# A graph layer's attention: GpSimd makes the units' shifts, TensorE turns them 12 steps after the fold

**Profiler page.** How to read it: one execution, slowest core, us unless ns; L and a number is a source line. 1 busy time by engine, 2 the same in 40 slices (tenths; PEclk the granted TensorE clock), 3 DMA queues, 4 the chain that set the end, 5 groups by cost and what they waited for, 6 DMA issues and landing times. The chain is left out here.

```text
span 3161.1 us, 41116 instructions
## 1 busy us (share of the span) xinstructions
PE 3052.2 (97%) x14012; PEld 2509.6 (79%) x14012; DVE 2611.4 (83%) x4511; ACT 1165.0 (37%) x1498; POOL 787.0 (25%) x715
## 2 busy tenths in 40 slices
PE   7999999988999999799999999999999999999998
PEld 6888888866888888677778888888888788878886
DVE  5777777756777777688989999999999998788886
ACT  2111111121111111233345556556556644465554
POOL 1256666543565555400000000100000000000000
PEclk9999999999999999999999999999999999999999
DMA  8943333243444444555655344356245424223331
GB/s 301 383 101 60 71 59 59 59 121 75 96 84 94 89 84 99 141 163 176 180 158 143 100 128 127 101 133 163 78 116 150 124 70 125 74 85 98 107 107 52
DMA packets 179005, 374.13 MB, mean 118 GB/s; under 512 B 79735, under 2 KB 81007, under 8 KB 178884
## 3 DMA queue, kind: packets, MB, share of 16 engines
q1 hardware_dynamic: 98484, 290.51, 31.3%
q0 software_dynamic: 74624, 64.77, 10.8%
q10 hardware_dynamic: 5776, 17.30, 1.6%
HBM read 281.65 MB, written 90.81 MB: 118 GB/s over the span
## 5 line engine op out<-in xcount | busy, mean ns | idle before, releaser
L1561 PE MATMUL G_acc<-values,whole_plain 125*125 125x257 f32 x5000 | 1099.3, 382 | 25.0 <-ACT xT_plain L1406 14.3
L1561 PEld LDWEIGHTS G_acc<-values,whole_plain 125*125 125x125 f32 x5000 | 938.2, 188 | 176.3 <-issue 16.8
L371 POOL DMA_INDIRECT counts<-E_twins_now,E_cells_now x392 | 654.9, 1671 | 308.0 <-DMA counts<-E_twins_now,E_cells_now 154.2
L1400 ACT ACTIVATE whole_plain<-whole_plain,G_asrc_slope 125x750 f32<-125x750 f32 (+1 forms) x400 | 377.7, 946 | 424.6 <-DVE whole_plain L1492 423.7
L1492 DVE SCALAR_TENSOR_TENSOR whole_plain<-whole_plain,G_asrc_most 125x750 f32<-125x750 f32 (+1 forms) x400 | 414.0, 1035 | 48.1 <-PE G_acc L1561 46.9
L1372 POOL DMA_DIRECT2D gat<-xT_plain x100 | 53.4, 535 | 1045.4 <-ACT xT_plain L1416 996.1
L264 PE MATMUL V_v_ps<-whole,xT_space 128*125 128x512 f32 x1200 | 285.9, 400 | 15.7 <-DVE xT_space L292 7.9
L264 PE MATMUL Q_q_ps<-whole,xT_space 128*125 128x512 f32 x1200 | 288.3, 399 | 9.2 <-DVE xT_space L292 9.2
L1030 DVE SCALAR_TENSOR_TENSOR N_least<-xT_plain,asrc_all,N_least 125x750 f32<-125x750 bf16 (+1 forms) x292 | 293.6, 1006 | 0.0
L264 PE MATMUL K_k_ps<-whole,xT_space 128*125 128x512 f32 x1200 | 287.4, 398 | 3.2 <-PEq L489 3.2
L264 PE MATMUL Q_mix_ps<-Q_mixer,xT_space 128*125 128x512 f32 x1200 | 284.6, 396 | 4.7 <-DVE xT_space L292 4.7
(11 more groups left out here) (191 smaller groups left out, 3185.5 us busy)
## 6 DMA issues: line engine op xcount, KB each, us to landing
whole_plain<-counts SPq DMA_DIRECT2D x222, 328.1 KB
counts<-K_zeros POOLq DMA_DIRECT2D x50, 763.5 KB, 9.4
whole_plain<-counts SPq DMA_DIRECT2D x68, 382.8 KB
xT_whole<-xnT SPq DMA_DIRECT2D x50, 500.0 KB, 3.6
E_row<-edge_keys ACTq DMA_DIRECT2D x25, 512.0 KB, 3.7
xnT<-xT_whole SPq DMA_DIRECT2D x25, 500.0 KB, 4.2
V_xT_other<-xnT SPq DMA_DIRECT2D x25, 500.0 KB, 4.0
gat<-xT_plain POOLq DMA_DIRECT2D x100, 125.0 KB, 2.4
```

The lines of the kernel that those rows point to most:

```text
L371: nc.gpsimd.indirect_dma_start(out=counts_cells, out_offset=bass.IndirectOffsetOnAxis(ap=self.cells_now[:, slot, c:c + 1], axis=0), in_=se ...
L1400: nc.scalar.activation(here, here, ACT.Exp, bias=asrc_slope[:, u % H, j:j + 1]).then_inc(exp_ready, 1)
L1561: m = nc.tensor.matmul(acc[0:T, t, 0:CW], weight[:, k % RING, t * T:(t + 1) * T], values[:, u % H, j, :], start=(j == 0), stop=(j == NT - 1))
```

**Starting point.**

| | before |
|---|---|
| time, median of 3 runs | 3161.47 us (3161.31 to 3163.38) |
| the profiled execution: time, span | 3162.93 us, 3161.1 us |
| TensorE matmul busy | 3052.2 us (97%) |
| VectorE busy | 2611.4 us (83%) |
| ScalarE busy | 1165.0 us (37%) |
| GpSimd busy | 787.0 us (25%) |
| granted TensorE clock, mean | 0.987 |
| the attention's matmuls (line 1561) | 1099.3 us busy, 25.0 us idle before them |
| TensorE busy, 2100 to 2400 us | 290.55 us |

**Reference program.**

```python
xp = (x @ W).reshape(N, H, C)                  # N=3125, H=4, C=256
a_src = jnp.einsum('nhc,hc->nh', xp, att_src)
a_dst = jnp.einsum('nhc,hc->nh', xp, att_dst)
e = jax.nn.leaky_relu(a_src[src] + a_dst[dst], 0.2)
m = jax.ops.segment_max(e, dst, num_segments=N)
ee = jnp.exp(e - m[dst])
z = jax.ops.segment_sum(ee, dst, num_segments=N)
out = jax.ops.segment_sum(xp[src] * (ee / z[dst])[:, :, None], dst, num_segments=N)
out = jax.nn.relu(out.reshape(N, H * C) + bias)
```

**Change tried.** The shifts of units 2 to 15 are computed by GpSimd, in seven operations with waits between them, instead of four on VectorE. TensorE turns them 12 steps after `fold_at` instead of 8, and ScalarE copies them at 14 instead of 10. `fold_at` of a pair's second unit moves from 11 to 17 steps after the first's, and with it all that hangs on it. On GpSimd an even unit's iteration broadcasts the odd unit's rows ahead of the store of sums instead of after it. Units 0 and 1 still go by VectorE's `shift`.

```diff
@@ -1051,6 +1051,23 @@
                                      tr[0:T, 0:len(tiles) * T].rearrange("p (t s) -> p t s", s=T),
                                      AX.X, ALU.min).then_inc(self.floor_ready, 1)
 
+    def shift_by_pool(self, pool, chain, u):
+        nc, n = self.nc, group(u)
+        dst = self.adst_all[:, GROUP_AT[u // H]:GROUP_AT[u // H] + n, u % H]
+        raised, top = self.raised[:, 0:n], self.top[:, 0:n]
+        pool.wait_ge(self.floor_ready, 2 * u + 2)
+        pool.wait_ge(self.shifts_turned, u)
+        chain.step(nc.gpsimd.tensor_tensor(raised, dst, self.floor[:, 0:n], ALU.subtract))
+        chain.settle()
+        chain.step(nc.gpsimd.tensor_scalar(top, raised, 0.0, 1.0 - SLOPE, ALU.max, ALU.mult))
+        chain.step(nc.gpsimd.tensor_scalar(raised, raised, SLOPE, None, ALU.mult))
+        chain.step(nc.gpsimd.tensor_scalar(self.shifts[:, n:2 * n], dst, SLOPE, None, ALU.mult))
+        chain.settle()
+        chain.step(nc.gpsimd.tensor_tensor(top, top, raised, ALU.add))
+        chain.settle()
+        nc.gpsimd.tensor_tensor(self.shifts[:, 0:n], dst, top, ALU.subtract).then_inc(self.shifts_ready, 1)
+        nc.gpsimd.tensor_tensor(self.shifts[:, n:2 * n], self.shifts[:, n:2 * n], top, ALU.subtract).then_inc(self.shifts_ready, 1)
+
     def shift(self, dve, chain, u):
         nc, n = self.nc, group(u)
         dst = self.adst_all[:, GROUP_AT[u // H]:GROUP_AT[u // H] + n, u % H]
@@ -1329,7 +1346,7 @@
 
     def fold_at(u):
 
-        return 2 * NT * (u // 2) - LEAD + 11 * (u % 2)
+        return 2 * NT * (u // 2) - LEAD + 17 * (u % 2)
 
     TWO_HEADS = STEPS - 2 * NT + 4
     FIRST_ROWS = min(s for s, (at, _, _) in enumerate(staged) if at >= TWO_HEADS + 12)
@@ -1372,6 +1389,8 @@
                     pool.dma_start(a["gat_dram"][(at + t) * T:(at + t + 1) * T, h * C:(h + 1) * C],
                                    sums[:, t, 0:C]).then_inc(gat_stored, 16)
 
+            chain = Chain(pool, link)
+
             def broadcast(u):
                 nearest.store(pool, u)
                 if u >= 2:
@@ -1382,12 +1401,14 @@
                 if u == UN - 2:
                     pool.wait_ge(multiplied, TWO_HEADS)
                     fed.constants(pool)
+                if u % 2 == 0 and u:
+                    broadcast(u + 1)
                 if u >= 1:
                     store(u - 1)
                 if u % 2 and u + 2 < UN:
+                    nearest.shift_by_pool(pool, chain, u + 1)
                     broadcast(u + 1)
-                elif u % 2 == 0 and u:
-                    broadcast(u + 1)
+                    nearest.shift_by_pool(pool, chain, u + 2)
             store(UN - 1)
             pool.wait_ge(gat_stored, 16 * banks_before(UN))
 
@@ -1459,7 +1480,7 @@
                 if u >= 1 and 8 <= j < 8 + group(u - 1):
                     scale(u - 1, j - 8)
                 for v in range(2, UN):
-                    if k == fold_at(v) + 10:
+                    if k == fold_at(v) + 14:
                         nearest.copy_shifts(act, tr, v)
                 if k == TWO_HEADS + 17:
                     fed.rows_high(act, 0)
@@ -1477,7 +1498,7 @@
 
         @block.vector
         def _(dve):
-            chain, rows_chain = Chain(dve, link), Chain(dve, fed.link)
+            rows_chain = Chain(dve, fed.link)
             nc.vector.tensor_scalar(asrc_most[:, :, :], asrc_all[:, :, :], 1.0 - SLOPE, None, ALU.mult).then_inc(terms_ready, 1)
             nc.vector.tensor_scalar(asrc_slope[:, :, :], asrc_all[:, :, :], SLOPE, None, ALU.mult).then_inc(terms_ready, 1)
             dve.wait_ge(terms_ready, 2)
@@ -1529,7 +1550,6 @@
                         nearest.floors(dve, tr, v, 0)
                     if k == fold_at(v) + 6:
                         nearest.floors(dve, tr, v, 1)
-                        nearest.shift(dve, chain, v)
                 if u >= 1 and j == 6:
                     invert(u - 1)
                 if k == TWO_HEADS + 3:
@@ -1568,7 +1588,7 @@
                         nearest.turn(pe, tr, v, 0)
                     if k == fold_at(v) + 4:
                         nearest.turn(pe, tr, v, 1)
-                    if k == fold_at(v) + 8:
+                    if k == fold_at(v) + 12:
                         nearest.turn_shifts(pe, tr, v)
                 if k == TWO_HEADS + 14:
                     pe.wait_ge(evacuated, banks_before(H))
```

**Predicted.** During the attention's folds VectorE (296.34 of 300 us busy) and TensorE (290.55) have no slack. Late rows add 45 us and VectorE's relief takes 6: 3161.5 + 45 - 6 = 3200, likeliest 3198, range 3180 to 3212 us.

**After the run.** Run time went up by 1.3%.

The changed kernel takes 3205.43 us (median of 4 runs, 3200.24 to 3206.98), the kernel before 3161.84 us (median of 4): a ratio of 1.0131, 95% interval 1.0118 to 1.0144. That is 43.6 us slower. The forecast was 3198, 36.5 us slower; the measured time lies inside its range.

A forecast was written before the change was run, and what follows sets the result against it.

The forecast's parts named there:

- The copy moves four steps of 2.64 us, and the broadcast with it: Even units: shifts turned and copied four steps later; unit 6's broadcast lands some 8 to 9 us late, 11 at longest.
- Unit 2 loses nothing: Unit 2's boundary: no loss, since its broadcast took about 6 us.
- TensorE has about three weighted steps in hand: At the lift TensorE has 8 us of weighted steps in stock, so it loses only 4 to 7 us.
- the sum: 3161.5 + 45 - 6 = 3200: 8 us at each of five boundaries (units 4 to 12), 5 for unit 14, less VectorE's relief.
- Unit 14, whose steps hold no fold, loses 5: Last even unit's boundary, in steps without a fold: 5 us lost instead of 8.
- VectorE's relief: Four operations fewer per unit, at most 0.7 us in each of 14: some 8 us, perhaps 6 where VectorE sets the pace.
- GpSimd's seven operations fit in its idle time: Making the shifts of a unit on GpSimd was claimed to fit in that engine's idle time.
- The way to the other side: Broadcasts land in 6.2 us, rows at most 2 us late, TensorE's stock hides that: 3156 us; chance of faster 0.04.
- the freed DMA queues: A stalled VectorE also frees the DMA queues, so 3198 us is likelier than the sum's 3200.

**Why the prediction was right, and where its sizes were off.**

**The main cause.** The kernel is 43.6 us slower because the rows of shifts of the even units from 4 to 14 land 8.8 to 10.6 us (4.3 at unit 10) after VectorE wants them for the unit's first lift. ScalarE copies the shifts four steps later, store and broadcast still take some 16 us, and before the change they arrived with almost nothing to spare: the rows of units 4 to 12 landed 0.0 to 1.6 us before the lift. For unit 6 the broadcast was issued at 2053.46 and the lift ran at 2068.45; the DMA issues of the kernel before between 2050 and 2070 us (size, us from issue to landing) have it as

```profile
whole_plain<-shifts POOLq DMA_DIRECT2D x1, 732.4 KB, 13.4
```

which leaves 1.6 us. In the changed kernel VectorE waits 56.2 us in seven waits, where it waited 0.3 us once. With the schedule of the change and VectorE still making the shifts the kernel took 3206.13 us against 3164.62 of before; with the GpSimd work kept and the even units' rows broadcast ahead of time, so that nobody waits for them, it took 3159.28 (these rows then carry the shifts of two units before; the work and the bytes are the same). So the lateness is the cause. With this schedule the move to GpSimd adds little to it: the ratio to the kernel before is 1.0131 with the shifts on GpSimd and 1.013 with them on VectorE.

**Step by step.**

- *The copy moves four steps of 2.64 us, and the broadcast with it.* Right. Of the 10.6 us of delay, 8.8 to 10.6 us came out as a wait at the lift in five of the six boundaries from unit 4 on. The forecast was 8 to 9, and 11 for the longest broadcast; the margin was a little smaller than it assumed.
- *Unit 2 loses nothing.* Right: its broadcast is a fast one (6 us); the lift waited 2.6 us and TensorE not at all.
- *TensorE has about three weighted steps in hand and loses 4 to 7 us at a boundary; the sum takes 8 us for each of five.* The mechanism was right and the spread too narrow: TensorE stood 3.3 us at unit 4, 8.8, 7.9 and 8.9 at units 6, 8 and 12. At unit 10 it stood 7.9 us for GpSimd (below). That is 36.9 us for the five, where the sum had 40. With VectorE making the shifts and half of the delay, instead of all of it, TensorE's waits for weighings fell from 35.3 to 14.1 us and the price from 41.5 to 12.5 us, which is what a stock of weighted steps does.
- *Unit 14, whose steps hold no fold, loses 5.* Mis-sized: VectorE waited 8.8 us for the rows, TensorE 1.8 us.
- *What was left out: the clock.* After the long stops the matmuls run slower for a while. Stretches of the changed kernel around the stop before unit 6 (length, busy us and matmuls of TensorE, weight loads, VectorE, ScalarE, GpSimd, then the granted clock as a share of full speed, DMA share, GB/s):

```profile
2060.00:2080.00 20.00, 20.00 (x97) 17.27 (x96) 16.70 (x19) 8.46 (x10) 5.93 (x6) 1.00 0.46 106
2080.00:2090.00 10.00, 1.24 (x7) 0.74 (x5) 2.84 (x4) 1.75 (x2) 0.00 (x0) 0.70 0.22 78
2090.00:2100.00 10.00, 10.00 (x36) 8.13 (x37) 10.00 (x12) 5.72 (x12) 0.00 (x0) 0.78 0.26 75
2100.00:2120.00 20.00, 20.00 (x95) 17.33 (x94) 20.00 (x25) 10.93 (x13) 8.71 (x7) 1.00 0.38 109
```

  In the ten microseconds behind the stop TensorE is busy throughout and gets 36 matmuls done, where the fully clocked stretches have 48 in ten. That is a quarter of 10 us, 2.5 us, of extra busy time after the wait is over. Not all of it need be lost: VectorE's weighing for the fourth step behind the stop ended only at 2098.5, and TensorE was done with the third at 2100.2, so of the 2.5 us some 1.6 were left as delay there. The granted clock of 0.78 is a mean over the stretch of the levels 1.2 and 2.4 GHz. Summed over the kernel the attention's matmuls are busy 1110.4 us instead of 1099.3, 11.1 us more. This excess comes and goes with the stops: with the same schedule and VectorE making the shifts it was 1113.0 us, with half of the delay 1107.8, and with rows that nobody waits for 1098.3. The Trainium skill, "TensorE: Matmul & The Clock Gate", section "What's actually happening", says that the lower clock is the default and that activity releases it; the trace agrees, with 0.78 behind a stop of 8.8 us and 1.00 from 2100 us on.

- *VectorE's relief brings 6 us.* Not seen in the changed kernel: it was 43.6 us slower than before with the shifts on GpSimd, and 41.5 us slower with the same schedule and the shifts on VectorE. With nobody waiting for the even units' rows the kernel was 5.3 us faster than before, which fits the 6 us but does not show it, as the rows were also broadcast earlier there.
- *GpSimd's seven operations fit in its idle time.* In sum yes, each in its place no. Beside a busy VectorE they are long, here for unit 6, in the changed kernel:

```profile
2055.77 0.53 POOL L1060 TENSOR_TENSOR N_raised<-adst_all,N_floor 125x6 f32<-125x6 f32 x1
2056.40 1.73 POOL L1062 TENSOR_SCALAR N_top<-N_raised 125x6 f32<-125x6 f32 x1
...
2063.37 0.94 POOL L1069 TENSOR_TENSOR N_shifts<-N_shifts,N_top 125x6 f32<-125x6 f32 x1
```

  The chain ends at 2064.3, eight and a half microseconds after it began, and TensorE's turn comes at 2064.90. VectorE's four took 0.6 us (from 1780.96 to 1781.6 us in the kernel before). With the turn and the copy put back to 8 and 10 steps and GpSimd making the shifts, no rows were late, but TensorE waited 30.3 us for GpSimd in nine waits and the kernel took 3183.3 us. So neither of the two places tried was good: at the early one TensorE waits for GpSimd, at the late one the rows come late. A place between the two was not run with GpSimd making the shifts.

- *The way to the other side*, broadcasts that land in 6.2 us, did not come: the median was 12.3 us, after 12.7 before. Nor do these medians show much of the freed DMA queues for which the forecast went from 3200 to 3198.

**Why the total came close.** In part that was luck. Ahead of the attention's matmuls and of the one turn TensorE stood 32.2 us more than before, against 39 in the forecast sum (45 for the boundaries less 6 of relief); the 11.1 us of slower matmuls, which the sum did not have, made up for the difference and a little more.

**One stop had another cause.** Before unit 10 the first GpSimd operation took 15.65 us. The timeline of the changed kernel at that place:

```profile
2345.50 15.65 POOL L1060 TENSOR_TENSOR N_raised<-adst_all,N_floor 125x6 f32<-125x6 f32 x1
...
2359.26 0.98 DVE L1030 SCALAR_TENSOR_TENSOR N_least<-xT_plain,asrc_all,N_least 125x750 f32<-125x750 bf16 x1
2360.17 0.92 DVE L1526 SCALAR_TENSOR_TENSOR whole_plain<-whole_plain,xT_whole 125x750 f32<-125x750 f32 x1
...
2361.25 0.27 POOL L1062 TENSOR_SCALAR N_top<-N_raised 125x6 f32<-125x6 f32 x1
...
2362.73 0.37 PE L1089 MATMUL G_tr<-ident,N_shifts 125*12 125x125 f32 x1 [7.95 <-POOL N_shifts L1069]
...
2367.92 1.00 DVE L1513 SCALAR_TENSOR_TENSOR whole_plain<-whole_plain,G_asrc_most 125x750 f32<-125x750 f32 x1 [6.83 <-PE G_acc L1581]
```

VectorE's instructions followed each other without a gap up to 2361.09, 17 of them begun while that operation ran; 0.06 us later the GpSimd operation ended, and the next six took 0.20 to 0.27 us each. It ended only when VectorE stood still, and VectorE stood still (6.83 us, for TensorE's line 1581) only because TensorE did, which was waiting for GpSimd. The rows of unit 10 were then only 4.3 us late at the lift. This stop takes the place of one of the others (the same schedule with VectorE making the shifts had a wait of 5.8 us for a weighing there), so it seems to add little to the total. The Trainium skill, "SBUF — State Buffer", section "Who interferes with whom", says that a VectorE instruction with two SBUF inputs contends with a GpSimd instruction that reads SBUF, and calls the port pair that they share an exclusive lock. The trace agrees as to the contention: 0.20 to 0.27 us for a GpSimd operation beside an idle VectorE, mostly 0.5 to 1.8 us beside a streaming one. Why this one operation missed every gap for 15.65 us, when most pass after one or two VectorE instructions, stays open.

**What to carry to other kernels.**

Before an operation is moved later to make room for a slower engine, follow its result to the reader and take the margin from the timeline: here a store and a broadcast of some 16 us left at most 1.6 us before the reader, and what a later copy took beyond that became a wait of the reader. Cost the wait at the engine that sets the pace, with its stock of finished work taken off (two steps late cost 12.5 us, four 41.5), and add the slower clock behind each long stop, here a third more on top of TensorE's idle time (11.1 us on 32.2). GpSimd is no free helper while VectorE streams: seven operations on 125x6 elements took 8.5 us of latency for what VectorE did in 0.6.

**What the runs showed that was not expected.**

- A GpSimd operation on 125x6 elements takes 0.20 to 0.27 us beside an idle VectorE, mostly 0.5 to 1.8 us beside a streaming one, and once 15.65 us, until VectorE's first gap. In the kernel whose rows nobody waits for, one took 13.35 us.
- A TensorE stop of 8.8 us was followed by 2.5 us of extra busy time in the next ten, at a granted clock of 0.78.
- In the kernel before, the broadcasts of units 2 and 3 (rows of 7 tiles) landed in 6.2 and 6.6 us, those of units 4 to 15 (6 tiles) in 11.6 to 15.6 us, though they carry fewer bytes. No run here tells why.
